# Attention's first one and a half row tiles of logits computed inside layer 0's upper part, ring slots renamed, one wait moved

## The edit

The logits of row tile 0 and half of those of row tile 1 are computed between the steps of layer 0's upper part, in pieces of 1024 columns, one piece each three steps: twelve in the steps m = 3 to 36 and six in m = 126 to 141. The other six pieces come among the post steps behind layer 0. The row tile is loaded into `e_over`, and the mask is written over it. Tile 0's two exponentials follow split m = 44 and 46 on ScalarE, and tile 1's two bends m = 121 and 125. So that slots 2 and 3 hold nothing stored when attention wants them, the order of ring slots in layer 0 is permuted by `SLOT0`, and unit (2, 2) is stored to the scratch tensor in place of unit (1, 1). `oT` is moved behind `e_over`'s memory, with a filler ahead of it. VectorE's wait for `d_ready` moves from the first step of the upper part to behind it. The diff, cut to its core (other uses of a slot number get `SLOT0[...]` around them, and `exps` is defined earlier on ScalarE):

```diff
@@ -63,7 +63,12 @@
...
-STORED0 = [(0, 0), (0, 2), (6, 3), (5, 3), (4, 2), (4, 3), (3, 2), (3, 3), (2, 1), (2, 3), (1, 1), (1, 2)]
+SLOT0 = (2, 0, 1, 3)
+EARLY = 2
+EARLY_EXPS, EARLY_BEND, EARLY_PIECES = (44, 46), (121, 125), 6
+PIECE = QCOLS
+
+STORED0 = [(0, 0), (0, 2), (6, 3), (5, 3), (4, 2), (4, 3), (3, 2), (3, 3), (2, 1), (2, 2), (2, 3), (1, 2)]
...
@@ -150,10 +155,11 @@
...
         lo_more = sb("lo_more", [P, ROWS], F32R)
-        oT = [sb(f"oT{e}", [P, ROWS]) for e in range(2)]
         pq = sb("pq", [P, R4, 2 * F])
         sink = sb("sink", [P, R4, F], BF16)
         sink2 = sb("sink2", [P, R4, F], BF16)
+        sb("room", [P, ROWS])
+        oT = [sb(f"oT{e}", [P, ROWS]) for e in range(2)]
 
...
@@ -341,7 +350,7 @@
         def slot_of0(k):
 
             b, j = next((b, j1 + k - RUN_START[r]) for r, (b, j1, _) in enumerate(RUNS) if k < RUN_START[r + 1])
-            return b, j, UNITS0.index((b, j // QT)) % QUARTERS
+            return b, j, SLOT0[UNITS0.index((b, j // QT)) % QUARTERS]
...
-            unit_end = [RUN_START[BELOW + ORDER0.index(b)] + QT * (c + 1) - R4 * b for b, c in UNITS0]
+            def load_early(t):
+
+                sp.dma_start(e_over[:, :], adj_d[t * P:(t + 1) * P, :]).then_inc(row_in, 16)
+
+            sp.wait_ge(f_done, BLOCKS)
+            sp.wait_ge(f1_summed, 2)
+            sp.wait_ge(y2_done, 2)
+            load_early(0)
 
             def unit_used(n):
                 if UNITS0[n] in STORED0:
-                    sp.wait_ge(at_stored[n % QUARTERS], 16 * STORED0_AFTER[n])
+                    sp.wait_ge(at_stored[SLOT0[n % QUARTERS]], 16 * STORED0_AFTER[n])
                 else:
                     sp.wait_ge(turned, unit_end[n])
 
             for n, (b, c) in enumerate(UNITS0):
-                slot = n % QUARTERS
+                slot = SLOT0[n % QUARTERS]
                 if n < QUARTERS:
-                    quarter_used(BLOCKS - 1, slot)
+                    quarter_used(BLOCKS - 1, n)
                 else:
                     unit_used(n - QUARTERS)
+                if n == 2 * QUARTERS:
+                    sp.wait_ge(masked, 2)
+                    load_early(1)
                 first = max(b * ROWS - c * QCOLS, 0)
                 sp.dma_start(quarter[slot][:, :, first:QCOLS],
...
 
             for e in range(2):
-                unit_used(len(UNITS0) - QUARTERS + e)
-                sp.dma_start(ring[:, e, :], adj_d[e * P:(e + 1) * P, :]).then_inc(adj_in[e], 16)
-            for u in range(1, TILES // 2):
+                unit_used(len(UNITS0) - QUARTERS + SLOT0.index(e))
+                sp.dma_start(ring[:, e, :], adj_d[(EARLY + e) * P:(EARLY + e + 1) * P, :]).then_inc(adj_in[e], 16)
+            for u in range(2, TILES // 2):
                 for e in range(2):
                     sp.wait_ge(biased, u * 4 + (2 * e - 2))
                     sp.dma_start(ring[:, e, :], adj_d[bass.ds(u * (2 * P) + e * P, P), :]).then_inc(adj_in[e], 16)
...
@@ -810,6 +835,12 @@
                     store_at0(m)
                 if k == RUN_START[BELOW] + LAG:
                     keep_part(BELOW - 1)
+                for c in range(2):
+                    if k == RUN_START[BELOW] + EARLY_EXPS[c]:
+                        exps(0, 0, c)
+                    if k == RUN_START[BELOW] + EARLY_BEND[c]:
+                        act.wait_ge(turned, unit_end[len(UNITS0) - QUARTERS])
+                        bend(1, 1, c)
...
+
+            def first_tiles():
+
+                act.wait_ge(turned, STEPS)
+                for c in range(2):
+                    bend(2, 2, c)
+                for g in range(BUFS):
+                    take_e(0, g, True)
+                for c in range(2):
+                    act.wait_ge(masked, EARLY * 2 - 1 + c)
+                    bend(3, 3, c)
+                for c in range(2):
+                    take_e(0, BUFS + c, True)
+                    exps(1, 1, c)
+                for c in range(2):
+                    take_e(0, BUFS + 2 + c, True)
+                    act.wait_ge(et_turned, (c + 1) * (GROUPS // 2))
+                    bend(4, 4, c)
...
                 for i in range(2 * R4):
@@ -957,32 +1000,23 @@
                     def bend_part(c):
                         if not first:
                             settle(act_carry, et_turned, t * GROUPS + ((c + 1) * (GROUPS // 2) - 4 * GROUPS))
-                        elif i == 3:
-                            act.wait_ge(post_done, BLOCKS)
-                        elif i > 3:
+                        else:
                             act.wait_ge(et_turned, (i - 4) * GROUPS + (c + 1) * (GROUPS // 2))
-                        elif i:
-                            act.wait_ge(turned, STEPS)
-                            act.wait_ge(at_stored[i + 1], 16 * STORED0_AFTER[len(UNITS0) - QUARTERS + i + 1])
                         bend(t, i, c)
 
-                    if first and i < 3:
-                        for c in range(2):
-                            if i:
-                                bend_part(c)
-                    elif first and i == 3:
-                        for c in range(2):
-                            exps(0, 0, c)
-                            bend_part(c)
+                    if first and i < 4:
+                        continue
+                    if first and i == 4:
+                        first_tiles()
                     else:
                         j = (i - 3) % 8
-                        beside(t - 4, (i - 4) % 8, first and i == 4,
+                        beside(t - 4, (i - 4) % 8,
                                (lambda: exps(t - 3, j, 0), lambda: exps(t - 3, j, 1),
                                 lambda: bend_part(0), lambda: bend_part(1)))
...
@@ -1240,36 +1274,74 @@
...
+            def early_logits(t, k):
+
+                c, i, h = k // 6, k % 6 // 2, k % 2
+                q = 2 * c + (k % 2 if i == 2 else (k % 6) // 2)
+                part = slice(q * PIECE, (q + 1) * PIECE)
+                a, lg = e_over[:, part], LG[t][:, part]
+                if k == 0:
+                    dve.wait_ge(row_in, 16 * (t + 1))
+                if i < 2 and h == 0:
+                    dve.wait_ge(bent, t * 2 + (c + 1))
+                    dve.tensor_tensor(lg, lg, a, ALU.mult)
+                if i < 2 and h == 1:
+                    ins = dve.tensor_scalar(a, a, 0.0, MASKED, ALU.is_le, ALU.mult)
+                    if i == 1:
+                        ins.then_inc(biased, 1)
+                if i == 2:
+                    dve.wait_ge(biased, t * 2 + (c + 1))
+                    if h == 1:
+                        dve.wait_ge(piece_masked, t * 2 + (c + 1))
+                    elif t + c:
+                        dve.wait_ge(masked, t * 2 + c)
+                    ins = dve.tensor_tensor_reduce(lg, lg, a, 1.0, -3e38 if q == 0 else mx[:, (q + 1) % 2:(q + 1) % 2 + 1],
+                                                   ALU.add, ALU.max, mx[:, q % 2:q % 2 + 1])
+                    ins.then_inc((piece_masked, masked)[h], 1)
+                if k == 11:
+                    dve.wait_ge(masked, t * 2 + 2)
+                    dve.tensor_scalar(negm[:, t:t + 1], mx[:, 1:2], -1.0, None, ALU.mult).then_inc(m_ready, 1)
+
             for m in range(STEPS - RUN_START[BELOW]):
                 split_lo0(RUN_START[BELOW] + m)
                 if m == 0:
                     for j in range(4):
                         features0(BLOCKS - 1, j)
-                    dve.wait_ge(d_ready, 2)
+                if m % 3 == 0 and 0 < m <= 36:
+                    early_logits(0, m // 3 - 1)
+                if m % 3 == 0 and 0 <= m // 3 - 42 < EARLY_PIECES:
+                    early_logits(1, m // 3 - 42)
                 for o in range(BLOCKS):
                     if m == RUN_START[BELOW + o + 1] - RUN_START[BELOW] + LAG:
                         take_sums0(o)
                     if 0 <= m - POST0[o] < POST0_STEPS:
                         post0(o, m - POST0[o])
             take_sums0(BLOCKS - 1)
+            early_logits(1, EARLY_PIECES)
             for j in range(7):
                 post0(BLOCKS - 1, j)
+            for k in range(EARLY_PIECES + 1, EARLY_PIECES + 4):
+                early_logits(1, k)
+            for j in range(7, POST0_STEPS):
+                post0(BLOCKS - 1, j)
+            for k in range(EARLY_PIECES + 4, 12):
+                early_logits(1, k)
+            dve.wait_ge(d_ready, 2)
 
 
             def logits(t, i, beside):
 
                 a, lg = ring[:, i % 2, :], LG[i % 4]
-                dve.wait_ge(adj_in[i % 2], (t - i % 2) * 8 + 16 * (ROWTILE_USES + 1))
+                dve.wait_ge(adj_in[i % 2], (t - EARLY - i % 2) * 8 + 16 * (ROWTILE_USES + 1))
...
-                    if isinstance(n, int) and n == 1:
+                    if n == EARLY * 2 + 1:
                         dve.wait_ge(spent, STEPS)
-                    else:
-                        dve.wait_ge(masked, n - 1)
+                    dve.wait_ge(masked, n - 1)
...
```

(42 more changed lines are left out.)

## The computation

```python
def _L0_gnn_ref(X, adj, W, b):            # layer 0
    adj_hat = adj + jnp.eye(N)
    d = 1.0 / jnp.sqrt(jnp.sum(adj_hat, axis=1))
    return relu((adj_hat * d[:, None] * d[None, :]) @ (X @ W) + b)

def _L1_gnn_ref(inlayer, inlayer2, adj, W1, w2, b2, w3, b3):   # layer 1, attention
    in_fts = jnp.einsum('ne,he->nh', inlayer2, W1)
    logits = adj * ((in_fts @ w2 + b2)[:, None] + (in_fts @ w3 + b3)[None, :])
    bias_mat = -1e9 * (1.0 - (adj > 0))
    return softmax(leaky_relu(logits, 0.01) + bias_mat, axis=1) @ inlayer
```

## The kernel as it stood

| | |
|---|---|
| median of three runs | 1473.35 us |
| the profiled execution | 1474.38 us, span 1472.6 us |
| busy in the span: TensorE, VectorE, ScalarE | 1283.5, 1167.8, 1063.2 us |
| mean granted clock of TensorE | 0.957 |
| 20 us of layer 0's upper part (from 320 us): TensorE, VectorE, ScalarE busy | 20.00, 16.77, 15.41 us |
| 20 us of attention (from 640 us): the same | 19.33, 19.79, 20.00 us |

### Profiler output for the unedited kernel

How to read it: one execution, slowest core, us unless ns; L and a number is a source line. 1 busy time by engine, 2 the same in 40 slices (tenths; PEclk the granted TensorE clock), 3 DMA queues, 4 the chain that set the end, 5 groups by cost and what they waited for, 6 DMA issues and landing times.

```text
span 1472.6 us, 22624 instructions
## 1 busy us (share of the span) xinstructions
PE 1283.5 (87%) x8198; PEld 1090.2 (74%) x8198; DVE 1167.8 (79%) x1993; ACT 1063.2 (72%) x1932; POOL 398.2 (27%) x887
## 2 busy tenths in 40 slices
PE   5377998999947998998899899999999989999990
PEld 3256776888847988888888888777788767777780
DVE  3879996688779999999999567777777766777772
ACT  3457777677758998998899557766666766777662
POOL 0011002000000101101110103666555542665546
PEclk9779998999977999999999999999999999999995
DMA  9999875889964444444444536555656455567620
GB/s 326 395 383 371 347 276 204 313 314 354 351 266 172 172 172 145 151 171 165 172 172 172 228 124 257 234 225 223 259 224 229 172 229 229 229 246 300 236 62 14
DMA packets 80719, 341.84 MB, mean 232 GB/s; under 512 B 3680, under 2 KB 13024, under 8 KB 73440
## 3 DMA queue, kind: packets, MB, share of 16 engines
q1 hardware_dynamic: 67216, 315.11, 56.4%
q10 hardware_dynamic: 13392, 25.30, 4.5%
HBM read 313.13 MB, written 27.26 MB: 231 GB/s over the span
## 4 chain that ended last, share of the span: by engine, by line
PE 36%; DVE 32%; POOL 17%; DMA 6%; issue 4%; SPq 3%; ACT 2%; POOLq 0%; ACTq 0%
POOL ps L1390 8%; PE TP L623 6%; PE TP L535 6%; DVE ring L1277 5%; DVE ring L1267 5%; DVE R L1273 4%; DMA ring<-in_adj_dram 4%; PE OT L557 4%; PE OT L559 4%; PE OT L558 4%; PE OT L646 3%; PE OT L647 3%; PE OT L648 3%; DVE e_beside L1277 3%; DVE e_beside L1267 2%
## 5 line engine op out<-in xcount | busy, mean ns | idle before, releaser
L684 PE MATMUL OT<-H,ET 128*128 128x128 f32 x2048 | 284.8, 283 | 41.0 <-ACT ET L943 39.7
L684 PEld LDWEIGHTS OT<-H,ET 128*128 128x128 f32 x2048 | 250.8, 193 | 65.8 <-ACT ET L943 62.0
L832 ACT ACTIVATE hi<-TP 128x512 fp32r<-128x512 f32 x256 | 152.4, 597 | 126.8 <-PE TP L535 126.1
L1115 DVE TENSOR_TENSOR lo<-TP,hi 128x512 fp32r<-128x512 f32 x256 | 175.1, 687 | 67.5 <-ACT hi L832 65.8
L1068 DVE TENSOR_TENSOR lo<-TP,hi 128x512 fp32r<-128x512 f32 x256 | 172.7, 687 | 66.9 <-ACT hi L762 64.2
L762 ACT ACTIVATE hi<-TP 128x512 fp32r<-128x512 f32 x256 | 151.7, 597 | 95.2 <-PE TP L623 84.9
L535 PE MATMUL TP<-idf,ring 128*128 128x128 f32 x1280 | 191.8, 272 | 0.0
L535 PEld LDWEIGHTS TP<-idf,ring 128*128 128x128 f32 x1280 | 159.5, 140 | 41.9 <-issue 0.2
L623 PE MATMUL TP<-idf,ring 128*128 128x128 f32 x1024 | 159.5, 280 | 21.1 <-DMA ring<-in_adj_dram 21.0
L623 PEld LDWEIGHTS TP<-idf,ring 128*128 128x128 f32 x1024 | 132.4, 145 | 59.6 <-DMA ring<-in_adj_dram 16.6
L943 ACT ACTIVATE ET<-TP 128x512 f32<-128x512 f32 x256 | 143.2, 629 | 12.5 <-PE TP L669 12.4
(11 more groups left out here) (197 smaller groups left out, 3016.5 us busy)
## 6 DMA issues: line engine op xcount, KB each, us to landing
ring<-in_adj_dram SPq DMA_DIRECT2D x120, 2048.0 KB, 8.9
ring<-at_scratch SPq DMA_DIRECT2D x24, 2048.0 KB, 7.9
at_scratch<-ring ACTq DMA_DIRECT2D x24, 1024.0 KB, 10.8
ring<-in_adj_dram SPq DMA_DIRECT2D x4, 1024.0 KB, 7.6
H<-in_L_gnn_inlayer_dram SPq DMA_DIRECT2D x2, 1024.0 KB, 8.2
e_beside<-in_L_gnn_inlayer_dram SPq DMA_DIRECT2D x2, 1024.0 KB, 13.4
out_dram<-X SPq DMA_DIRECT2D x8, 256.0 KB, 7.0
W<-in_L_gnn_W_dram ACTq DMA_DIRECT2D x1, 128.0 KB, 4.1
```

What stands on the lines that cost most here:

```text
L684: mm = pe.matmul(OT[i // R4][:, r * P:(r + 1) * P], ET[:, g % BUFS, k, :], H[:, g * R4 + k, :], start=(g == 0 and k == 0), stop=(g == GROU ...
L832: act.activation(HI[n % DEEP].rearrange("p (r m) -> p r m", r=R4), src, ACT.Copy)\
L1115: dve.tensor_tensor(LO[n % DEEP].rearrange("p (r m) -> p r m", r=R4), src, HI[n % DEEP].bitcast(F32).rearrange("p (r m) -> p r m", r=R4), ...
```

## On the chip

New time over old: 0.9944, so faster.

The changed kernel takes 1466.38 us (median of five, 1464.85 to 1467.98) against 1474.53 us before in the same comparison: ratio 0.9944, 95% interval 0.9931 to 0.9956, so 8.2 us less. That is faster by more than 0.3%, but 8 us more than forecast and outside the range. The profiled execution has a span of 1465.2 us, 7.4 less than before.

The account below looks back on a forecast made before the run. The prediction took TensorE to bound layer 0's upper part and VectorE to bound attention after it. A gain of 18.8 us less 4 of costs gave 15 us, so 1458.5 us, 8 times in 10 between 1453.5 and 1465.5.

Parts of the forecast that it names:

- what bounds the kernel around the change: TensorE paces layer 0's upper part, VectorE's 144 splits standing idle 49.4 us before them; behind layer 0 VectorE bounds attention.
- its list of pieces: Between layer 0 and tile 2's logits: 18 of 24 quarter pieces leave VectorE's chain, so tile 2 starts 18 us earlier.
- the pieces cost layer 0 little: Layer 0: some 17 us of pieces go into 49 us of VectorE's gaps; holding up splits costs 1.5 us.
- the moved wait for GpSimd: Start of layer 0's upper part: this wait cost 0.67 us there; moving it raises the gain to 18.8 us.
- the loads of layer 0's end: With the DMA full, unit (1,2) waits for the store of (2,2) and a 2 MB row tile is loaded: 2 us lost.
- the price of the new mix in layers 2 and 3: Layers 2 and 3: the new stored units give runs of eight transposed units alone, costing 0.5 us.
- strongest way to a slower end: Late loads stall TensorE in layer 0's last units and later layers lose balance: 20 us, 1479 us; slower given 0.02.

## Looking back

### Why the prediction was right in direction and wrong in size

**The main cause of the measured outcome.** The change has two parts that add up. Computing one and a half row tiles of attention's logits inside layer 0 gains 16 to 20 us. Storing unit (2,2) for later layers in place of (1,1) loses 9 to 12. With the old list of stored units the changed kernel took 1456.64 us, 19.7 less than the kernel before beside it (15.9 between the spans of the two traces); with the new list it took 1466.38, 8.2 less than the kernel before in that comparison. The new list alone made the kernel before slower, 1485.43 us against 1476.38. In the traces the loss is 2.3 us in layer 0 and 6.6 in layer 2; layer 3 changed by 0.5.

**Right: what bounds the kernel around the change.** The forecast said that TensorE paces layer 0's upper part with VectorE having 49 us of gaps, and that VectorE paces attention. From layer 0's last sums to the third row tile's logits there were 30.2 us before and 12.2 after, 18.0 less, as the forecast had it from its list of pieces. (Its own terms give 431.2 for the start of tile 2 and not 431.6, which changes nothing.) Attention kept the lead of 14.5 us to its last tile.

**Right: the pieces cost layer 0 little.** 1.5 us were set against them. With the old stored units, layer 0's upper part took 187.0 us from ScalarE's first bend to VectorE's last sums, and 186.8 before: 0.3 us more, with the 0.7 us of the moved wait for GpSimd in it, in one trace each. The 17 us of pieces vanish in VectorE's gaps.

**Right in size by luck, wrong in mechanism: the loads of layer 0's end.** Two us were set aside because the load of unit (1,2) must now wait for the store of (2,2). It does, and costs nothing: it landed 1.9 us ahead of its first step with the change, and 4.8 ahead in the kernel before with the new list alone. What TensorE waited for was unit (1,1), whose load stands behind the store of (2,1) in every kernel. With stores of (2,2) in flight beside it that load took 12.1 us with the change, 12.1 in the kernel before with the new list, and 12.0 in the kernel with a shorter GpSimd chain; without them it took 8.4 before, 7.7 with the old list put back and 8.7 with neither unit stored. The new list cost 2.3 us of layer 0's upper part in the changed kernel (a wait of 1.9 us, then 3.4 us at the lower clock), 4.9 in the kernel before (3.2 us, then 6.8 at the lower clock), and 0.1 in one more run of the same layer 0 code, where the wait was 1.2 us and the clock stayed up.

**Wrong: the price of the new mix in layers 2 and 3.** This is the step that failed. The forecast saw that the list gives runs of steps whose transposes are already stored, with none beside them that TensorE must transpose, and put 0.5 us against it, without a working. That fits an even trade, in which row block 2 wins back what row block 1 loses in transposes. The traces say:

| layer 2, us from sums to sums | block 1 | block 2 | block 3 | block 4 |
|---|---|---|---|---|
| before | 33.3 | 36.5 | 37.2 | 37.2 |
| the whole change | 36.8 | 38.8 | 38.8 | 36.5 |
| the change, old stored units | 33.3 | 36.5 | 37.2 | 37.2 |
| before, new stored units | 36.8 | 38.8 | 37.2 | 37.2 |
| the change, neither unit stored | 36.8 | 35.7 | 37.2 | 38.8 |
| the change, shorter GpSimd chain | 36.8 | 35.6 | 36.4 | 36.1 |

- Block 1 pays in full: 3.5 us for eight more steps of four transposes, 0.44 us each. Its step pace is TensorE's own (with the change TensorE is busy for all 37.5 us of 871.6 to 909.1).
- Block 2 has eight fewer steps to transpose and is 2.3 us slower. Its last sixteen steps (the forecast says eight) all come from units stored transposed: VectorE and ScalarE read them from the ring in SBUF, and not as fresh transposes in PSUM. Beside its steps run the post steps of block 1, with a chain of small dependent operations on GpSimd, and VectorE and ScalarE wait for its results at fixed places in their programs, with the splits that TensorE needs behind them: ScalarE 4.9 us for the norm ahead of its logarithm (2.3 before), VectorE 4.4 us for the scale (2.2 before). That these engines come early would not by itself make the block longer. The chain got longer: its two logarithms, 19 operations each that wait for no other engine here, took 10.6 and 11.6 us, against 9.0 and 9.6 in the kernel with neither unit stored, where only (2,2) differs and the chain begins at the same 13.7 us into the block. That is 3.5 us more of chain and 3.1 us more of block. GpSimd's rows, first with the change, then with neither stored:

```profile
922.46 1.19 POOL L1460 TENSOR_TENSOR ps<-sq,half 128x4 f32<-128x4 f32 x1
...
924.53 4.12 POOL L1460 TENSOR_TENSOR ps<-ps,mone 128x4 f32<-128x4 f32 x1
...
932.82 0.20 POOL L1460 TENSOR_TENSOR sc<-ps 128x4 f32<-128x4 f32 x1
933.10 1.63 POOL L1460 TENSOR_TENSOR ps<-sq,half 128x4 f32<-128x4 f32 x1
...
944.45 0.20 POOL L1460 TENSOR_TENSOR sc<-ps 128x4 f32<-128x4 f32 x1
```

```profile
916.95 1.19 POOL L1460 TENSOR_TENSOR ps<-sq,half 128x4 f32<-128x4 f32 x1
...
918.93 1.80 POOL L1460 TENSOR_TENSOR ps<-ps,mone 128x4 f32<-128x4 f32 x1
...
925.79 0.20 POOL L1460 TENSOR_TENSOR sc<-ps 128x4 f32<-128x4 f32 x1
926.07 1.62 POOL L1460 TENSOR_TENSOR ps<-sq,half 128x4 f32<-128x4 f32 x1
...
935.43 0.20 POOL L1460 TENSOR_TENSOR sc<-ps 128x4 f32<-128x4 f32 x1
```

  The kernel before with the new list has 10.6 and 11.6 us again, and 38.8 for the block; the kernel before and the one with the old list put back have 9.0 and 9.6, and 36.5. With 12 of the chain's 52 operations left out it's 8.8 and 8.5, and the block 35.6. The block ends 2.9 to 3.3 us behind the chain's second logarithm in each of them, and 4.5 behind it where the chain was shortened. So the end of the chain sets block 2. The same operations are slower where VectorE's splits read stored steps; the last section has the numbers. That the splits are the reason is read from the timing and was not tried by itself.
- Block 3 took 1.6 us more in the changed kernel's trace, where TensorE's clock fell behind idle slices:

```profile
950.00:954.00 4.00, 3.44 (x19) 2.50 (x18) 0.61 (x2) 2.23 (x4) 3.21 (x9) 1.00 0.00 0
954.00:958.00 4.00, 2.33 (x9) 1.82 (x10) 4.00 (x7) 1.28 (x4) 0.00 (x0) 0.85 0.00 0
958.00:962.00 4.00, 3.84 (x11) 2.57 (x11) 3.85 (x14) 0.99 (x6) 0.57 (x1) 0.50 0.00 0
```

With the new list in the kernel before, the same block took 37.2 us, and with neither unit stored block 4 had the same 6.8 us at the lower clock and took 38.8. So this part isn't the list's alone, and what brings the clock down in one kernel and not in another was not tried.

In sum layer 2's first four intervals grow from 144.3 to 150.9 us, 6.6 us where the forecast had 0.5 for both layers. The forecast's strongest way to a slower end was that late loads stall TensorE and the layers behind lose their balance, at 20 us; the two came to about half of that, and the gain outweighed them.

**Still open.** Blocks 5 to 7 of layer 2 take 39.5 to 40.2 us in every kernel, and the shorter chain does nothing for blocks 6 and 7. They have one stored unit or none, and in the kernel before TensorE is busy for 37.5 of 40.2, 38.4 of 39.6 and 39.5 of 39.5 us of them, so that it sets the pace there wholly or nearly; the 2.7 us that it stands in block 5 were not followed up. Nor was it tried whether (2,2) could be stored at no cost if its steps were taken in turn with steps of another block that TensorE transposes.

### What to carry to other kernels

A change that moves work often brings a small rearrangement to make room for it; price that on its own, stage by stage, down to the last stage that uses it. Here one entry of a list ate about half of what the move gained. Taking work from the engine that is busiest pays only in stretches that it paces: where a serial chain on another engine is met at fixed places in program order, quicker steps just arrive at the wait sooner, and if the new steps slow that chain's own instructions, the stretch gets longer. So read the chain's length from both traces, and not only the waits for it. And a store that is added delays more than the load that waits for it: look also at the loads that are in flight beside it and are needed soon.

### What the runs showed of the hardware

- With the DMA full, the 2 MB load of unit (1,1) took 12.12 us in the changed kernel, 12.06 in the kernel before with the new list and 12.04 with the shorter chain, all with stores of (2,2) beside it. Without these stores it took 8.4 us before, 7.7 with the old list put back, and 8.7 with neither unit stored (the row below, from that kernel's chain of waits).

```profile
376.52 8.72 DMA ring<-in_adj_dram
```

- An idle gap can cost TensorE twice. In the kernel before with the new list, the four transposes behind its wait of 3.2 us took 1.11 us, against 0.66 in the changed kernel, where the clock was still up; the next four took 0.85 in both, at the lower clock, and 0.44 once it was back. The Trainium skill, "TensorE: Matmul & The Clock Gate", Part 1, ties the clock to how busy the array has been; the granted clocks of 0.50 and 0.78 behind idle slices agree. But a gap need not bring the clock down: in layer 2 TensorE was busy for 2.33 of 4 us in the changed kernel (from 954 us) and in the one with the old list put back (from 946.24 us), and the clock fell in the first and stayed at 1.00 in the second.
- GpSimd's small operations on 128x4 numbers take 0.20 to 0.25 us and follow each other every 0.3 us, as long as VectorE is idle or splits fresh transposes (mean 0.21 us, in layer 2 with the change). Those that ran beside splits of stored steps alone, whose two inputs both lie in SBUF, took 0.39 us in the mean and up to 0.65. A power, 1.04 us where VectorE is idle, took 4.12 us at 924.53 us in the changed kernel, beside six such splits. At the same place of the chain it took 4.22 and 4.21 in the two other kernels that store (2,2) and not (1,1), and 1.71 to 1.81 in the three that don't.
